# Routing of a mixture of experts moved into the attention ahead of it, chunk by chunk, with a region of rows per expert

### What does this kernel compute?

```python
x = x + _L1_xattn_ref(_layernorm(x), ctx, ctx, mask, Wq, Wk, Wv, Wo, bo)   # 16 heads of 64
x = x + _L1_ffn_ref(_layernorm(x), router_w, router_b, w1, b1, w2, b2)

def _L1_ffn_ref(x, router_w, router_b, w1, b1, w2, b2):       # 8 experts, K = 2
    def _expert_ffn(xf, wa, ba, wb, bb):
        h = xf @ wa.T + ba
        h1, h2 = jnp.split(h, 2, axis=-1)                      # 512 each
        return (jax.nn.silu(h1) * h2) @ wb.T + bb
    logits = x @ router_w.T + router_b
    topk_val, topk_idx = jax.lax.top_k(logits, K)
    weights = jax.nn.softmax(topk_val, axis=-1)
    ...        # sum over the two picked experts of weights * _expert_ffn(x)
```

### What was edited?

The second norm, the router, the top two, the positions and the scatters run inside `fused_attention`, in five chunks of 4, 4, 4, 2 and 2 groups. A group is normed, transposed and given its logits some units after its last block is done; when a chunk is complete, its top two, positions and scatters follow over the next units, two or three scatters to a unit. The last group and the last chunk are done behind the attention's last unit. Each expert has a region of 8,192 rows in `slots_in`, and a slot's position is its rank among that expert's slots, counted from the start of the region; `slots_in` grows from 39 times 512 to 69,120 rows; a table `START` tells the experts' stage where a tile begins. The blank rows are written at the start of the program, by a DMA that ScalarE issues. The normed rows of two chunks share the memory of the weights' staging buffer, and the ring `VF` of value tiles has 6 places in place of 7.

```diff
+SPARE = (NT - 2 * NTOK // TILE) * TILE
+CHUNKS = ((0, 4), (4, 4), (8, 4), (12, 2), (14, 2))
...
-    FB, PB = 7, 3
+    FB, PB = 6, 3
...
-    for slot in range(-1, NU):
+    routing = {}
+    sending = {}
+    for g in range(NG - 1):
+        schedule(8 * g + 12, ("rt", g))
+        schedule(8 * g + 13, ("lg", g))
+    for c, (g0, groups) in enumerate(CHUNKS[:-1]):
+        at = 8 * (g0 + groups) + 6
+        for i, part in enumerate("abc"):
+            routing[at + i] = (part, c)
+        schedule(at + 3, ("cnt", c))
+        routing[at + 3], routing[at + 4] = ("d", c), ("e", c)
+        rate = 3 if c == 2 else 2
+        for i in range(2 * GB * groups):
+            sending.setdefault(min(at + 5 + i // rate, NU), []).append((c, i))
+    schedule(NU, ("rt", NG - 1), ("lg", NG - 1), ("cnt", len(CHUNKS) - 1))
+    for slot in range(-1, NU + 1):
         for key in fronts.get(slot, ()):
             place[key] = len(place)
...
-        raw = sb("raw", [64, 4, NH * P])
+        shared = sb("shared", [P, 2 * MOST * 2 * ROW])
+        raw = shared[0:64, 0:4 * NH * P].rearrange("p (t w) -> p t w", t=4)
+        XN = shared[:].rearrange("p (a b k r) -> p a b k r", a=2, b=MOST, k=2)
...
+                def root2(g):
+                    pool.wait_ge(ve2_done, g + 1)
+                    nc.gpsimd.tensor_tensor(rstd2[:], ve2[:], const.minus_half[:, 0:GB], ALU.pow).then_inc(rstd2_done, 1)
...
+                def twin(g):
+                    c, at = chunk_of(g)
+                    rows = XN[:, c % 2, at * GB:(at + 1) * GB]
+                    pool.wait_ge(xn2_done, GB * (g + 1))
+                    nc.gpsimd.tensor_copy(rows[:, :, 1, 0:P], rows[:, :, 0, 0:P]).then_inc(twin_done, 1)
+                    nc.gpsimd.tensor_copy(rows[:, :, :, P].bitcast(I32), ids[:, g * GB:(g + 1) * GB, :]
+                                          ).then_inc(ids_done, 1)
+
+                def send(c, i):
+                    g0, groups = CHUNKS[c]
+                    if i == 0:
+                        pool.wait_ge(placed, 4 * (c + 1))
+                        pool.wait_ge(twin_done, g0 + groups)
+                        pool.wait_ge(ids_done, g0 + groups)
+                    b, k = i // 2, i % 2
+                    nc.gpsimd.indirect_dma_start(
+                        prep.XS, bass.IndirectOffsetOnAxis(ap=POS[:, k, g0 * GB + b:g0 * GB + b + 1], axis=0),
+                        XN[:, c % 2, b, k, :], None).then_inc(sent[c], 16)
+
                 pool.wait_ge(w_loaded, 80)
+                pool.wait_ge(gate_loaded, 64)
                 mask(0)
                 root(0)
                 weigh(0)
@@ -955,8 +1053,23 @@
                         root(g + 1)
                     if n % 8 == 3 and g + 1 < NG:
                         mask(g + 1)
+                    if n % 8 == 2 and g:
+                        root2(g - 1)
                     if n + 1 < NU:
                         weigh(n + 1)
+                    if n % 8 == 3 and g:
+                        twin(g - 1)
+                    for c, i in sending.get(n, ()):
+                        send(c, i)
+                for c, i in sending.get(NU, ()):
+                    send(c, i)
+                root2(NG - 1)
+                twin(NG - 1)
+                last = len(CHUNKS) - 1
+                for i in range(2 * GB * CHUNKS[last][1]):
+                    send(last, i)
+                for c, (g0, groups) in enumerate(CHUNKS):
+                    pool.wait_ge(sent[c], 16 * 2 * GB * groups)
...
+                    if key[0] == "rt":
+                        g = key[1]
+                        if g:
+                            act.wait_ge(ring_full, place["lg", g - 1] + 1)
+                        nc.scalar.copy(RT[0][:], R[:, bank, :]).then_inc(hi_done, 1)
+                        return
...
+                def exp_odds(c):
+                    CB = GB * CHUNKS[c][1]
+                    act.wait_ge(odds_done, c + 1)
+                    nc.scalar.activation(odds[:, 0:CB], odds[:, 0:CB], ACT.Exp).then_inc(odds_exp, 1)
...
+                    if key[0] == "lg":
+                        g = key[1]
+                        at = next(g - g0 for g0, groups in CHUNKS if g0 <= g < g0 + groups)
+                        dve.wait_ge(ring_full, k + 1)
+                        done(nc.vector.tensor_tensor(
+                            LG[:, at * GB * NE:(at + 1) * GB * NE].rearrange("p (b e) -> p b e", e=NE),
+                            R[:, bank, 0:GB * NE].rearrange("p (b e) -> p b e", e=NE),
+                            gb_all[:].unsqueeze(1).to_broadcast([P, GB, NE]), ALU.add))
+                        settle()
+                        dve.sem_inc(ring_done[bank], 1)
                         return
                     dve.wait_ge(hi_done, hi_at[key] + 1)
+                    if key[0] == "rt":
+                        nc.vector.tensor_tensor(RT[1][:], R[:, bank, :], RT[0][:].bitcast(F32), ALU.subtract
...
+                def scaling2(g):
+                    c, at = next((c, g - g0) for c, (g0, groups) in enumerate(CHUNKS) if g0 <= g < g0 + groups)
+                    dve.wait_ge(rstd2_done, g + 1)
+                    if at == 0 and c >= 2:
+                        dve.wait_ge(sent[c - 2], 16 * 2 * GB * CHUNKS[c - 2][1])
+                    for j in range(GB):
+                        b = g * GB + j
+                        nc.vector.tensor_scalar(XN[:, c % 2, at * GB + j, 0, 0:P], X[:, b, :], MV[:, b, 0:1],
+                                                rstd2[:, j:j + 1], ALU.subtract, ALU.mult).then_inc(xn2_done, 1)
+
+                def variance2(g):
+                    dve.wait_ge(mv_done, GB * (g + 1))
+                    nc.vector.tensor_scalar(ve2[:], MV[:, g * GB:(g + 1) * GB, 1], EPS, None, ALU.add
+                                            ).then_inc(ve2_done, 1)
+
...
+                    p = pick[i][:, 0:CB * NE].rearrange("p (b e) -> p b e", e=NE)
+                    m, k = best[i][:, 0:CB], key_max[:, 0:CB]
+                    settle()
+                    done(nc.vector.tensor_reduce(m, x, AX.X, ALU.max))
+                    settle()
+                    done(nc.vector.tensor_tensor(p, x, m.unsqueeze(2).to_broadcast(wide), ALU.is_equal))
+                    settle()
+                    done(nc.vector.tensor_tensor(p, p, C[:, RANK:RANK + NE].unsqueeze(1).to_broadcast(wide), ALU.mult))
+                    settle()
+                    done(nc.vector.tensor_reduce(k, p, AX.X, ALU.max))
+                    settle()
+                    done(nc.vector.tensor_tensor(p, p, k.unsqueeze(2).to_broadcast(wide), ALU.is_equal))
+
+                def route_a(c):
+                    choose(0, LG, GB * CHUNKS[c][1])
+
+                def route_b(c):
+                    CB = GB * CHUNKS[c][1]
+                    settle()
+                    done(nc.vector.scalar_tensor_tensor(l2[:, 0:CB * NE], pick[0][:, 0:CB * NE], MASKED,
+                                                        LG[:, 0:CB * NE], ALU.mult, ALU.add))
+                    choose(1, l2, CB)
+
+                def route_c(c):
+                    CB = GB * CHUNKS[c][1]
+                    settle()
+                    nc.vector.tensor_tensor(both[:, 0:CB * NE].rearrange("p (e b) -> p b e", b=CB),
+                                            pick[0][:, 0:CB * NE].rearrange("p (b e) -> p b e", e=NE),
+                                            pick[1][:, 0:CB * NE].rearrange("p (b e) -> p b e", e=NE), ALU.add
+                                            ).then_inc(picked, 1)
+                    nc.vector.tensor_tensor(odds[:, 0:CB], best[1][:, 0:CB], best[0][:, 0:CB], ALU.subtract
+                                            ).then_inc(odds_done, 1)
+
+                def route_d(c):
+                    CB = GB * CHUNKS[c][1]
+                    k = place["cnt", c]
+                    bank = k % R3
+                    ahead, column = R[:, bank, 0:CB * NE], R[:, bank, MOST * NE:(MOST + CB) * NE]
+                    u, at = upto[:, 0:CB * NE], slot_at[:, 0:CB * NE]
+                    dve.wait_ge(ring_full, k + 1)
+                    settle()
+                    done(nc.vector.tensor_tensor_scan(u, C[:, GO[CB]:GO[CB] + CB * NE], column, 0.0, ALU.mult, ALU.add))
+                    settle()
+                    done(nc.vector.tensor_tensor(at, u, column, ALU.subtract))
+                    settle()
+                    nc.vector.tensor_tensor(at, at, ahead, ALU.add).then_inc(ring_done[bank], 1)
+                    dve.wait_ge(ring_done[bank], k // R3 + 1)
+                    done(nc.vector.tensor_tensor(at.rearrange("p (e b) -> p e b", b=CB),
+                                                 at.rearrange("p (e b) -> p e b", b=CB),
+                                                 base[:].unsqueeze(2).to_broadcast([P, NE, CB]), ALU.add))
+                    settle()
+                    done(nc.vector.tensor_tensor(base[:], base[:], u.rearrange("p (e b) -> p e b", b=CB)[:, :, CB - 1],
```

(194 more changed lines are left out.)

279 lines of the change are left out of this document (37 added, 242 removed).

### What did one profiled run look like?

The page is one execution under the profiler, slowest core; times in us unless marked ns, Lnnn a source line. Parts: engine busy times, 40 slices in busy tenths (PEclk is TensorE's granted clock), DMA queues, the critical chain, the costliest instruction groups (busy, mean ns, idle before and its releaser), DMA issues. The chain is left out here.

```text
span 2574.7 us, 38357 instructions
## 1 busy us (share of the span) xinstructions
PE 2061.1 (80%) x12390; PEld 1748.2 (68%) x12390; DVE 1686.8 (66%) x3663; ACT 1165.7 (45%) x2196; POOL 722.3 (28%) x820
## 2 busy tenths in 40 slices
PE   5988988989568899976999999999970008999992
PEld 5988888888356677765888888888850006777771
DVE  6666666665567877764787878787763005777775
ACT  3545545544334444433555555555540005555551
POOL 3212212210413400001222222222244762444441
PEclk9998999988789999997999999999995559999996
DMA  1000000000099400003444444444401116666666
GB/s 30 14 14 7 13 13 7 13 2 1 0 153 188 148 0 0 0 20 79 124 121 122 119 125 127 120 125 124 127 19 38 53 49 214 198 218 205 202 217 196
DMA packets 292328, 228.07 MB, mean 89 GB/s; under 512 B 29973, under 2 KB 269081, under 8 KB 287008
## 3 DMA queue, kind: packets, MB, share of 16 engines
q1 hardware_dynamic: 283104, 209.44, 29.7%
q0 software_dynamic: 9088, 16.94, 1.9%
HBM read 141.87 MB, written 86.27 MB: 89 GB/s over the span
## 5 line engine op out<-in xcount | busy, mean ns | idle before, releaser
L945 POOL TENSOR_TENSOR L_Pm<-L_Pm,L_inv 128x616 f32<-128x616 f32 x128 | 155.8, 1217 | 517.7 <-DVE L_inv L1095 517.7
L2274 ACT ACTIVATE E_G<-E_U,E_B 128x512 f32<-128x512 f32 x256 | 176.6, 691 | 230.8 <-PE E_U L60 229.9
L701 PE MATMUL L_R<-L_V,L_PTs 77*128 77x72 f32 x2048 | 250.0, 276 | 0.0
L701 PEld LDWEIGHTS L_R<-L_V,L_PTs 77*128 77x128 f32 x2048 | 247.7, 195 | 2.8
L1958 POOL DMA_INDIRECT slots_out<-E_YS,E_XI x156 | 167.0, 1070 | 250.0 <-DVE E_YS L1991 207.0
L58 PE MATMUL E_Y<-E_GP,E_W 128*128 128x512 f32 x412 | 176.5, 428 | 47.8 <-DVE E_GP L2250 37.1
L397 POOL CAST L_kbd<-L_kst 32x308 fp32r<-32x308 f32 x256 | 112.4, 439 | 344.9 <-DVE L_kst L529 333.2
L2250 DVE TENSOR_TENSOR E_GP<-E_G,E_GP 128x512 fp32r<-128x512 f32 x256 | 189.3, 739 | 8.8
L1005 ACT COPY L_PTs<-L_PT 128x512 f32<-128x512 f32 x128 | 75.2, 588 | 262.6 <-PE L_PT L1214 262.6
L1976 DVE SCALAR_TENSOR_TENSOR E_G<-E_U,E_BI,E_SL 128x512 f32<-128x512 f32 x156 | 117.2, 751 | 114.9 <-ACT E_SL L2026 93.0
L455 ACT COPY L_PTs<-L_PT 77x512 f32<-77x512 f32 x256 | 138.3, 583 | 98.0 <-PE L_PT L681 95.7
(11 more groups left out here) (266 smaller groups left out, 5784.9 us busy)
## 6 DMA issues: line engine op xcount, KB each, us to landing
E_W<-weight_parts SPq DMA_DIRECT2D x39, 1024.0 KB, 5.9
L_VF<-values_flat SPq DMA_DIRECT2D x128, 256.0 KB
E_W<-weight_parts SPq DMA_DIRECT2D x39, 512.0 KB, 6.7
values_flat<-L_VR SPq DMA_DIRECT2D x64, 308.0 KB
slots_in<-E_blank SPq DMA_DIRECT2D x1, 10140.0 KB, 86.9
E_XI<-slots_in SPq DMA_DIRECT2D x39, 260.0 KB, 2.8
E_YI<-slots_out SPq DMA_DIRECT2D x16, 512.0 KB, 6.3
L_VF<-values_flat SPq DMA_DIRECT2D x128, 52.0 KB
```

What stands on the lines that cost most here:

```text
L701: last = pe.matmul(R[:, bank, k * VW:(k + wide) * VW], PTs[:, st % 2, slot // 4, slot % 4 * P:(slot % 4 + 1) * P], V[:, par, j, head:head ...
L945: nc.gpsimd.tensor_tensor(p, p, inv[:, n % PB].unsqueeze(2).to_broadcast([P, HH, KL]), ALU.mult).then_inc(p_done, 1)
L2274: nc.scalar.activation(G[:, c % 4, :], U[:, c % 4, :], ACT.Gelu, bias=B1[:, c:c + 1]).then_inc(g_done, 1)
```

### How fast was the old version?

| | |
|---|---|
| time, median of 3 runs | 2564.97 us (2557.15 to 2565.49) |
| time of the profiled execution | 2576.84 us |
| its span | 2574.7 us |
| granted TensorE clock, mean of the span | 0.904 of full speed |
| TensorE (PE) busy | 2061.1 us, 80% |
| VectorE (DVE) busy | 1686.8 us, 66% |
| ScalarE (ACT) busy | 1165.7 us, 45% |
| GpSimd (POOL) busy | 722.3 us, 28% |

### What was predicted before the run?

It took three stages in a row, 231 us behind the attention, as what the change removes, and TensorE as setting the attention's pace. 2565 - 189 + 75 + 5 = 2456 us, between 2418 and 2500 us.

### Faster or slower?

Faster: a run takes 3.8% less time than it did.

| | before | after |
|---|---|---|
| time, median of 4 runs | 2564.72 us | 2461.19 us (2459.08 to 2464.99) |
| ratio, 95% interval | | 0.9618 (0.9600 to 0.9636) |
| span of the profiled execution | 2574.7 us | 2459.7 us |
| granted TensorE clock, mean | 0.904 | 0.930 |
| VectorE busy | 1686.8 us | 1731.1 us |

The forecast was 2456 us with a range of 2418 to 2500 us; the time lies in it. Three of its terms were off, though, and partly made up for each other. The two medians are 103.5 us apart, while the ratio, taken against runs of the kernel before made beside the changed one, stands for 98 us; with the 2559.53 us that 13 later runs of the kernel before give as their median it is 98.3 us too.

The account below looks back on a forecast made before the run.

Parts of the forecast that it names:

- The rest behind the attention: Between second attention and first expert tile: one group's norm, transposes, logits, vector steps, leftover and 16 scatters stay, 42 us.
- The scatters: Behind the second attention: 16 scatters at 1.30 us each stay, 21 us.
- the vector steps: Behind the second attention: some 35 short vector steps of about 0.2 us stay, 7 us.
- the norm, transposes and logits: Behind the second attention: one group's norm, transposes and logits stay, about 9 us.
- seven scatters of the chunk before: Behind the second attention: leftover scatters of the chunk before stay, about 5 us.
- The attention pays 75 us: Inside the attention: the moved work costs 45 us of TensorE plus perhaps 30 us of stalls, 75 us.
- TensorE's added work: Inside the attention: 31 us of moved work becomes about 45 us with twelve 8-column matmuls per group, paid whole.
- The other 30 us of the forecast: Inside the attention: vector bursts and GpSimd's power and scatters ahead of a softmax's weighing stall TensorE perhaps 30 us.
- The scatters, feared as a stall: Inside the attention: scatters on GpSimd ahead of a softmax's weighing help stall TensorE, within perhaps 30 us.
- I allow 5 us: At the start: 36 MB of blank slots run about 300 us under the first attention, beside light loads; 5 us.
- The rival that was named: First attention: loads wait behind the 36 MB, adding up to 290 us, near 2745 us; slower by over 0.3%: 0.05.
- 189 forecast: Between second attention and first expert tile: of 231 us, 42 us stay, so 189 us go.

### Why was the prediction right?

**The main cause is that 231 us in a row behind the attention became 55 us.** In the kernel before, norm, router, top two and 128 scatters stood between the attention's last statistics and the first expert tile, with TensorE idle for most of it. Only 16 scatters, one group's norm and one chunk's vector steps were left there: 175.7 us less in the trace. That this is the cause was run backwards: with 32 scatters there instead of 16, the distance was 13.6 us longer and the kernel 11.8 us slower by the ratios (8.4 us by the medians). The time fell by 103.5 us by the medians and 98 us by the ratio, to 2461.19 us; 2456 us was forecast.

**The rest behind the attention was put at 42 us and measured 55 us.** The scatters were right (20 us for 16, at 1.26 us; 21 forecast), and so were the vector steps (7.1 us; 7) and the norm, transposes and logits (8 us; 9). One term was too small: seven scatters of the chunk before, the first of them under way, stood ahead of the last group's power on GpSimd and held VectorE for 7.9 us, where the forecast had 5 us; with four chunks of four groups that wait was gone. And one was missing: 12.2 us passed between the last scatter and the tile's load. In the kernel before it was 5.2 us, which the forecast had spread over the scatters (167 us for 128 of them, or 1.30 us each, where they ran 1.26 us apart), so for 16 scatters almost nothing was left of it. The other 7 us are not the clearing of semaphores (11.7 us without it), and 6 us of them are open.

**"The attention pays 75 us" was too much; it was 38 us in the traces and 55 to 57 us as a price.** Its mechanism was right in both parts. TensorE's added work was paid whole, but it was 27 us (15 groups of 1.8 us: 0.5 us of transposes, 1.3 us of twelve matmuls), not 45. The price of 0.11 us for a matmul was right, and with eight of the twelve left out the attention lost 11.4 us. The fault was in the adding: the forecast put the twelve on top of the 31 us that the moved stages held, but they take the place of seven matmuls of a group there, three of them 512 columns wide. The other 30 us of the forecast, for what the moved vector and GpSimd work stalls, came out as put. The vector steps of a complete chunk cost 7.1 to 7.5 us for each of the three large ones and 2.6 us for the small one. That they stall the units they stand in was shown by making ten steps of each chunk twice: 12.3 us of work, 14 us of attention. That VectorE was busy only 77% of the time in the kernel before (85% after) hid nothing, since in the units of a large chunk's steps it was busy 32.5 of 34.0 us. The scatters, feared as a stall, cost nearly nothing: with one to three of them in a unit the units were as long as before, but for four units that were 1.3 us longer, 5 us in all; what holds those four is open. With these shares, 57 us, nothing is left for the value ring of 6 places in place of 7. The 17 us between the traces' 38 and the price of 55 are most likely no property of the change: TensorE waited 24.1 us for context loads in the profiled execution of before and 7.2 us in that of after, and taking those waits out of the kernel before moved its timed runs by 0.13%, with no change inside the interval.

**"I allow 5 us" for the blank rows was, for its size, the worst term: it was 20 us.** The forecast looked at how much DMA the first attention needs over its length, and it needs little. But the first loads stand at the head of the chain. Their issues took 2.0 us each instead of 0.43 us, and the first work on a weight began at 28.4 us instead of the 8.5 us of the kernel before. With the same 36 MB asked for once those loads had landed, the kernel took 2435.5 us, 20.5 us less by the ratios: the place was the cost, not the size. The rival that was named, all loads behind the whole 283 us of the transfer, did not come about: the first loads, asked for on SyncE's queue, had landed by 28.4 us, while the transfer on ScalarE's, asked for at 3.8 us, took 282.7 us. The Trainium skill, on the page "DMA: Bandwidth & Descriptors", section "Issuing engines are not separate DMA queues", says that DMAs from different engines run on the same 16 DMA engines and interleave; the trace agrees as to the interleaving, by those two numbers. The price of it here was 2.0 us for an issue beside the blank transfer and 20 us of delay in all.

So the errors of +15 us at the start and +13 us behind the attention were met by some -18 us inside it. The direction, the main cause and its size (175.7 us, 189 forecast) were understood; that the sum came within 5 us was luck in part.

### What carries over to other kernels?

A stage whose work stands alone between two others is worth its whole length less what can't be moved; price the remainder by the number of items left behind the last unit, and look at what is queued ahead of them. Work moved into a full loop was paid whole here on the engine that sets the pace, and also on an engine with idle time on average when it comes in a burst ahead of that engine's part of the loop, so spread it or place it where the engine waits. A large fill that nobody waits for belongs behind the first loads, not ahead of them. When two traces differ by more than the timed runs do, look for a wait that one execution had and the others may not before its end is credited to the change.

### What was not expected of the hardware?

- A scatter of 128 rows took 1.26 us from one to the next wherever it ran: with all engines idle, and as two or three in a unit beside a busy VectorE (0.99 us busy and 0.3 us between them), at some 5 us to the attention for about 105 of them.
- Some of a chunk's vector steps were much longer than their kind when they met GpSimd's weighing of a softmax. These rows are from the changed kernel's timeline (start, us, engine, work):

```profile
1439.44 1.22 POOL L1016 TENSOR_TENSOR L_Pm<-L_Pm,L_inv 128x616 f32<-128x616 f32 x1 [5.15 <-DVE L_inv L1240]
...
1439.62 0.28 DVE L1290 TENSOR_REDUCE L_best<-L_LG 128x16 f32<-128x128 f32 x1
1439.93 0.87 DVE L1292 TENSOR_TENSOR L_pick<-L_LG,L_best 128x128 f32<-128x128 f32 x1
1440.84 0.29 DVE L1294 TENSOR_TENSOR L_pick<-L_pick,L_C 128x128 f32<-128x128 f32 x1
...
1445.41 1.22 POOL L1016 TENSOR_TENSOR L_Pm<-L_Pm,L_inv 128x616 f32<-128x616 f32 x1 [4.75 <-DVE L_inv L1240]
1445.65 1.12 DVE L1306 SCALAR_TENSOR_TENSOR L_l<-L_pick,L_LG 128x128 f32<-128x128 f32 x1
...
1453.28 1.22 POOL L1016 TENSOR_TENSOR L_Pm<-L_Pm,L_inv 128x616 f32<-128x616 f32 x1 [2.31 <-DVE L_inv L1240]
1453.53 1.53 DVE L1313 TENSOR_TENSOR L_both<-L_pick 128x128 bf16<-128x128 f32 x1
```

  The steps of 0.87 and 1.12 us start inside a 1.22 us operation of GpSimd and end 0.14 us after it; the step of 1.53 us starts inside the next one. The reduction before them, which reads one tile, started inside the same operation and took its ordinary 0.28 us. With four chunks of four groups the last chunk's steps have the same 128 columns and stand behind the attention, with no weighing beside them:

```profile
1952.26 0.29 DVE L1292 TENSOR_TENSOR L_pick<-L_LG,L_best 128x128 f32<-128x128 f32 x1
1953.56 0.29 DVE L1306 SCALAR_TENSOR_TENSOR L_l<-L_pick,L_LG 128x128 f32<-128x128 f32 x1
...
1955.50 0.69 DVE L1313 TENSOR_TENSOR L_both<-L_pick 128x128 bf16<-128x128 f32 x1
```

  So the three meetings lengthened VectorE's steps by 2.3 us in a large chunk, out of the 7 us that it costs. The Trainium skill, on the page "SBUF — State Buffer", section "SBUF: two separate sides", says that VectorE and GpSimd share a pair of ports that one of them holds for a whole instruction, among other cases where VectorE's instruction has two inputs in SBUF and GpSimd's reads SBUF; these rows agree with it. No run here took the meetings away inside the attention, so how much of the 2.3 us comes back there is not measured.
- The 36 MB of blank rows took 282.7 us when they came first and 248.1 us when they were asked for behind the first loads.
